# Attention probabilities of every block turned by DMA for heads 0 to 12, and one masked minimum of 1024 columns

## The chip, the cores and the metric

The program runs on the 8 cores of one Trainium2 chip, without collectives: cores 0 to 3 share the first of two sequences, cores 4 to 7 the second, and each core produces 256 of the 1024 rows of its sequence. The metric is the device time of the slowest core in microseconds. TensorE (PE) multiplies, VectorE (DVE), ScalarE (ACT) and GpSimd (POOL) do the element-wise work, SyncE (SP) issues the transfers.

## What is computed

Four residual layers on x of shape (2, 1024, 256), each on the layer-normalised x: a linear attention, a gated FFN, a latent causal softmax attention with 16 heads, and the FFN again. The change lies in the third layer:

```python
nq = _rmsnorm(x @ w_cq, q_norm_w)
q_nope = (nq @ w_dq_nope).reshape(b, s, h, d_nope).transpose(0, 2, 1, 3)
q_rope = (nq @ w_dq_rope).reshape(b, s, h, d_rope).transpose(0, 2, 1, 3)
nkv = _rmsnorm(x @ w_ckv, kv_norm_w)
...
scores = jnp.einsum('bhqd,bhkd->bhqk', q, k) * attn_scale
causal = jnp.tril(jnp.ones((s, s), dtype=bool))
scores = jnp.where(causal[None, None], scores, -jnp.inf)
probs = jax.nn.softmax(scores, axis=-1)
out = jnp.einsum('bhqk,bhkd->bhqd', probs, v)
out = out.transpose(0, 2, 1, 3).reshape(b, s, h * d_v)
return out @ w_proj
```

## The kernel before

A core owns two tiles of 128 query rows. Tile 0 lies in the first half of the sequence and sees 512 keys, of which a mask takes the later ones; tile 1 lies in the second half and sees 1024 keys, the first 512 of them without a mask. The projections are absorbed, so that keys and queries of a head are 128 wide and values 64 wide. Scores are stored negated, so the softmax starts from a minimum.

`latent_attention_and_ffn` writes out the instructions of each engine by hand; every engine goes through its own list in order and waits on semaphores. One head h goes as follows.

- TensorE, `scores(h, i)` (L1646): three matmuls of 512 columns for tile 0, six for tile 1, into PSUM. Tile 1 has two pairs of banks (`pair0`, `pair1`), used by turns, so head h waits until head h-2 has left its pair; tile 0 has one bank.
- VectorE, `whole_half` (L1359) and `masked_half` (L1365): the minimum of the unmasked 512 columns of tile 1, then the masked 512 columns with that as their start; for tile 0 the masked 512 columns.
- ScalarE, `exps` (L1514): the exponential and its row sums. Tile 1 stays in PSUM, tile 0 goes to SBUF (`wide`).
- The probabilities must be transposed (turned) to be multiplied with the values, as an fp16 value and an fp16 remainder. For tile 1, ScalarE writes the fp16 rows (`probs_rows_hi`, L1537), VectorE the remainder (`probs_rows_lo`, L1382, which frees the pair), and SP has each turned by one DMA transpose of 8 blocks of 128 x 128 into `b_p_hi` and `b_p_lo` (L1245). For tile 0, TensorE turns the four blocks in fp32 (`turn_probs`, L1664), ScalarE makes `b_p_hi` of them (`probs_hi`, L1529) and VectorE `b_p_lo` (`probs_lo`, L1376). In the last head TensorE turns both tiles.
- TensorE, `values(h, i)` (L1679): 36 matmuls of 64 columns for both tiles, three heads behind the scores. VectorE divides by the row sums (`keep_output`, L1391).
- TensorE, `query(h + 2)` (L1627), ScalarE `copy_query` (L1506) and GpSimd `split_query` (L1277) prepare the query of a later head.

The turned blocks have three buffers (`PT = 3`), the fp16 rows two: rows of head h wait until those of head h-2 have been turned. These lines of TensorE's loop set the order of a head:

```python
for h in range(H):
    if h >= 1:
        scores(h, 1)
        if h >= 3:
            values(h - 3, 1)
            values(h - 3, 0)
        turn_probs(h - 1, 0)
        scores(h, 0)
    if h + 2 < H:
        query(h + 2)
```

## Time and profile before

| | before |
|---|---|
| median of 3 runs, us | 226.9 (226.68 to 227.49) |
| the profiled execution's own time, us | 227.97 |
| span of its slowest core, us | 226.2 |
| spans of the eight cores, us | 225.0 to 226.2 |
| busy: PE, DVE, ACT, POOL | 93%, 69%, 57%, 41% |
| granted TensorE clock of the slowest core | 0.990 |

The profile follows one execution on every core; rows are those of core 6, one of the slowest. A span runs from the first to the last instruction, so the execution's own time is 1.8 us longer. Shares are means over stages with different limits: in the loop over the heads, from about 134 to 196 us, TensorE and VectorE are both close to full. A row of the timeline gives start and duration; operations overlap a little, so what an operation costs its engine is the distance from its start to the next one's start.

### The profile page before, as it was taken

To read this page: it belongs to the slowest core of one execution; us is meant where nothing else is said; L and a number is where in the kernel's file an instruction comes from. 1 tells how busy PE (TensorE), PEld (TensorE's weight loads), DVE (VectorE), ACT (ScalarE), POOL (GpSimd) and SP (SyncE) were. 2 spreads that over 40 slices of the span, in tenths; PEclk is the share of its full clock that TensorE was granted. 3 is DMA by queue.
4 is the path that set the end of the run, shared out by engine and by line. 5 is a ranking of instruction groups with operands and counts; after the bars stand their busy time and mean duration, and the time that the engine had idled before them with its cause. 6 is when DMAs were issued, how large, how long until landed. Compare 5 with 4: busy or idle time off the path is not lost.

```text
span 226.2 us, 4888 instructions; the slowest of 8 cores (225.0 to 226.2 us)
## 1 busy us (share of the span) xinstructions
PE 210.1 (93%) x1787; PEld 180.8 (80%) x1787; DVE 156.7 (69%) x393; ACT 128.6 (57%) x270; POOL 91.9 (41%) x157
## 2 busy tenths in 40 slices
PE   6769999888999999999999988999999999799994
PEld 6559988686888988887788666888888987699893
DVE  3655321896578365667879679999999999674453
ACT  2532766635534333344375379899899898643351
POOL 4417399443020000900465636775766745102000
PEclk9997999999999999999999999999999999999998
DMA  6979695001993000000000014959969799500001
GB/s 140 271 205 198 122 212 122 2 4 32 313 269 131 0 0 3 0 1 0 4 0 0 3 44 100 135 120 148 91 149 143 83 145 141 116 4 0 3 0 46
DMA packets 54776, 19.80 MB, mean 88 GB/s; under 512 B 44384, under 2 KB 54752, under 8 KB 54752
## 3 DMA queue, kind: packets, MB, share of 16 engines
q1 hardware_dynamic: 54752, 19.49, 44.6%
q8 instruction: 14, 0.23, 0.5%
q14 instruction: 10, 0.08, 0.1%
HBM read 11.36 MB, written 0.26 MB: 51 GB/s over the span
## 4 chain that ended last, share of the span: by engine, by line
DVE 24%; PE 18%; issue 5%; DMA 2%; POOL 1%; ACT 1%; DVEq 0%; POOLq 0%
DVE wide L1387 7%; DVE pair L1371 5%; DVE b_half_min L1362 4%; PE pair L1096 3%; DVE b_p_lo L1379 3%; PE pair L1754 2%; DMA b_p_lo<-wide 2%; PE pair L1611 2%; PE one L759 2%; PE one L1105 2%; PE one L1694 1%; PE pair L772 1%; DVE b_neg_max L1371 1%; DVE wide L1394 1%; PE pair L1600 1%
## 5 line engine op out<-in xcount | busy, mean ns | idle before, releaser
L1660 PE MATMUL pair<-b_kq 128*128 128x512 f32 x144 | 40.3, 405 | 2.2 <-DVE wide L1387 1.8
L1660 PEld LDWEIGHTS pair<-b_kq 128*128 128x128 f32 x144 | 24.7, 189 | 6.7 <-POOL b_kq L1282 1.5
L165 POOL TENSOR_TENSOR ln_var_eps<-ln_mv,eps 128x1 f32<-128x1 f32 (+3 forms) x13 | 2.6, 199 | 57.3 <-DVE ln_mv L158 57.2
L1694 PEld LDWEIGHTS one<-b_v,b_p_hi 128*128 128x128 f16 x384 | 17.4, 98 | 5.3 <-issue 5.3
L1694 PE MATMUL one<-b_v,b_p_hi 128*128 128x64 f16 x384 | 19.1, 193 | 1.4 <-DMA b_p_lo<-wide 1.4
L1525 ACT ACTIVATE pair<-pair,b_neg_max 128x1024 f32<-128x1024 f32 x15 | 16.3, 1088 | 5.8 <-DVE b_neg_max L1371 5.8
L1694 PE MATMUL one<-b_v,b_p_lo 128*128 128x64 f16 x192 | 18.5, 193 | 0.0
L1387 DVE TENSOR_TENSOR wide<-pair,wide 128x1024 f16<-128x1024 f32 x15 | 18.3, 1220 | 0.0
L967 PE MATMUL pair<-f_xt_hi,gu_hi 128*128 128x512 f32 x44 | 17.6, 400 | 0.3 <-ACT f_xt_hi L923 0.3
L930 ACT ACTIVATE f_gate<-pair,gate_s 128x512 f32<-128x512 f32 (+1 forms) x12 | 8.3, 689 | 16.8 <-PE pair L967 16.8
L967 PE MATMUL pair<-f_xt_hi,gu_lo 128*128 128x512 f32 x44 | 17.4, 396 | 0.0
L1694 PEld LDWEIGHTS one<-b_v,b_p_lo 128*128 128x128 f16 x192 | 17.0, 98 | 0.0
L873 DVE SCALAR_TENSOR_TENSOR f_hid<-pair,up_s,f_gate 128x512 f32<-128x512 f32 (+1 forms) x12 | 9.0, 748 | 9.5 <-ACT f_gate L930 9.5
L1544 ACT ACTIVATE wide<-pair 128x1024 f16<-128x1024 f32 x15 | 15.4, 1024 | 0.0
L933 ACT ACTIVATE f_h_hi<-f_hid 128x512 fp32r<-128x512 f32 (+1 forms) x12 | 7.6, 631 | 12.8 <-DVE f_hid L873 12.8
L1371 DVE CUSTOM_DVE_ANT_0 pair<-pair,mask,b_half_min 128x512 f32<-128x512 f32 x16 | 12.1, 759 | 2.7 <-PE pair L1660 0.5
L982 PE MATMUL one<-dn_hi,f_h_hi 128*128 128x256 f32 x48 | 13.5, 287 | 0.1
L967 PE MATMUL pair<-f_xt_lo,gu_hi 128*128 128x512 f32 x44 | 13.5, 395 | 0.0
L1290 POOL TENSOR_TENSOR b_r_sum<-b_row_sum,b_minus_one 128x2 f32<-128x2 f32 x16 | 11.1, 697 | 5.6 <-ACT wide L1525 5.6
L1280 POOL CAST b_kq<-b_q_raw 128x256 fp32r<-128x256 f32 x14 | 5.6, 399 | 19.1 <-ACT b_q_raw L1511 19.1
L982 PE MATMUL one<-dn_lo,f_h_hi 128*128 128x256 f32 x48 | 13.2, 281 | 0.0
L1525 ACT ACTIVATE wide<-pair,b_neg_max 128x512 f32<-128x512 f32 (+1 forms) x17 | 12.1, 711 | 1.0 <-DVE b_neg_max L1371 1.0
(221 smaller groups left out, 625.7 us busy)
## 6 DMA issues: line engine op xcount, KB each, us to landing
wide<-in_w_proj SPq DMA_DIRECT2D x1, 2048.0 KB, 13.7
wide<-in_w_dq_nope_t SPq DMA_DIRECT2D x1, 1536.0 KB, 8.1
x_res<-in_x SPq DMA_DIRECT2D x3, 256.0 KB, 6.6
wide<-in_gate_t SPq DMA_DIRECT2D x2, 320.0 KB, 6.3
wide<-in_up_t SPq DMA_DIRECT2D x2, 320.0 KB, 4.3
wide<-in_down_t SPq DMA_DIRECT2D x1, 640.0 KB, 6.1
w_dk<-in_w_dk_nope_t SPq DMA_DIRECT2D x1, 512.0 KB, 9.6
w_dv<-in_w_dv_t SPq DMA_DIRECT2D x1, 512.0 KB, 11.3
```

The costliest lines, as they stand in the source:

```text
L873: nc.vector.scalar_tensor_tensor(out=hid[rows, t % 2, :], in0=up[rows, :], scalar=L.up_s[rows, t:t + 1], in1=gate[rows, t % 2, :], op0=ALU ...
L930: nc.scalar.activation(gate[to, t % 2, :], g_b[t % 2][rows, :], ACT.Silu, scale=L.gate_s[rows, t:t + 1]).then_inc(gated, 1)
L967: mm = nc.tensor.matmul(dst, wt[:, kk, w], xt[:, kk, chunk(c)], start=(part == 0 and kk == 0 and n == 0), stop=(part == 1 and kk == KD - 1))
L982: mm = nc.tensor.matmul(y_of(i), h[:, t, i * P:(i + 1) * P], w[:, t, :], start=(t == 0 and n == 0 and i % 2 == 0), stop=(t == FT and n == ...
L1290: nc.gpsimd.tensor_tensor(r_sum[:, h % PT, :], row_sum[:, h % PT, :], minus_one[:, :], ALU.pow).then_inc(r_sum_done, 1)
L1362: nc.vector.tensor_reduce(half_min[:, h % 2:h % 2 + 1], s_b[1][h % 2][:, 0, :], AX_X, ALU.min).then_inc(half_min_done, 1)
L1371: nc.vector.tensor_tensor_reduce(out=s, in0=s, in1=L.mask[:, :, :].rearrange("p r n -> p (r n)"), scale=1.0, scalar=half_min[:, h % 2:h % ...
L1387: nc.vector.tensor_tensor(rows_lo[:, h % 2, :], s_b[1][h % 2].rearrange("p a n -> p (a n)"), rows_hi[:, h % 2, :], ALU.subtract).then_inc( ...
L1525: nc.scalar.activation(dst, src, ACT.Exp, scale=-1.0, bias=neg_max[:, h % 2, i:i + 1], accum_out=row_sum[:, h % PT, i:i + 1]).then_inc(exp ...
L1544: nc.scalar.activation(rows_hi[:, h % 2, :], s_b[1][h % 2].rearrange("p a n -> p (a n)"), ACT.Copy).then_inc(rows_hi_done, 1)
L1660: mm = nc.tensor.matmul(s_b[i][h % 2][:, a, :], q[:, h % 2, own], keys[:, a * CH:(a + 1) * CH], start=(n == 0), stop=(n == len(terms) - 1))
L1694: mm = nc.tensor.matmul(dst, pr[:, h % PT, first_block[i] + k, :], v16[:, k, v:v + RKV], start=(k == 0 and n == 0), stop=(k == last and n ...
```

## The change

- The mask has 1024 columns, the first 512 of them zero. For tile 1 the two VectorE operations become one masked minimum of 1024 columns (`masked`), which waits for all six score matmuls; `whole_half` and its semaphore go.
- For heads 0 to 12 tile 0 goes the way of tile 1: its exponential stays in PSUM, ScalarE writes fp16 rows of 512 columns, VectorE their remainder, and each DMA transpose turns 12 blocks in place of 8. TensorE's four transposes, `probs_hi` and `probs_lo` are left for tile 0 of heads 13 and 14 and for head 15. `BY_PE` is 13.
- Tile 0's scores get a second bank. On TensorE `values(h - 3)` goes behind `query(h + 2)`, on VectorE `keep_output(h - 3)` behind the remainder of tile 0, and on ScalarE `copy_query` and the rows of tile 1 ahead of tile 0's exponential.

```diff
+    L.nc.vector.memset(L.mask[:, 0:OWN_STEP, :], 0.0)
...
-        s_b = [[L.banks[4].unsqueeze(1)] * 2, [L.pair[0][:, :, :], L.pair[1][:, :, :]]]
+        s_b = [[L.banks[4].unsqueeze(1), L.banks[6].unsqueeze(1)], [L.pair[0][:, :, :], L.pair[1][:, :, :]]]
...
+        BY_PE = LAST - 2
...
-                    sp.wait_ge(rows_done, h + 1)
-                    sp.dma_start_transpose(turned[:, h % PT, at, :], rows[:, h % 2, :]).then_inc(signal[h % 2], 16)
+                    sp.wait_ge(rows_done[1], h + 1)
+                    if h < BY_PE:
+                        sp.wait_ge(rows_done[0], h + 1)
+                    n = BLOCKS if h < BY_PE else TPB
+                    sp.dma_start_transpose(turned[:, h % PT, 0:n, :], rows[:, h % 2, 0:n * P]).then_inc(signal[h % 2], 16)
...
-            def masked_half(h, i):
+            def masked(h, i):
 
                 dve.wait_ge(s_done[i], (i + 1) * (h + 1))
...
+                s = s_b[i][h % 2].rearrange("p a n -> p (a n)")
+                mask = L.mask[:, (1 - i) * OWN_STEP:, :].rearrange("p r n -> p (r n)")
+                nc.vector.tensor_tensor_reduce(out=s, in0=s, in1=mask, scale=1.0, scalar=MASKED,
                                                op0=ALU.add, op1=ALU.min, accum_out=neg_max[:, h % 2, i:i + 1]
                                                ).then_inc(max_done[i], 1)
...
             for h in range(1, H):
-                whole_half(h)
-                masked_half(h, 1)
-                probs_rows_lo(h - 1)
+                masked(h, 1)
+                probs_rows_lo(h - 1, 1)
+                masked(h, 0)
+                if h - 1 < BY_PE:
+                    probs_rows_lo(h - 1, 0)
+                else:
+                    probs_lo(h - 1, GROUPS - 1)
                 if h >= 3:
                     keep_output(h - 3)
-                masked_half(h, 0)
-                probs_lo(h - 1, GROUPS - 1)
...
-                if h >= 1 and i == 0:
-                    pe.wait_ge(exp_done[0], h)
+                if i == 0 and h >= BY_PE + 2:
+                    pe.wait_ge(exp_done[0], h - 1)
                 elif h >= 2:
-                    pe.wait_ge(rows_lo_done, h - 1)
+                    pe.wait_ge(rows_lo_done[i], h - 1)
...
             for h in range(H):
                 if h >= 1:
                     scores(h, 1)
-                    if h >= 3:
-                        values(h - 3, 1)
-                        values(h - 3, 0)
-                    turn_probs(h - 1, 0)
+                    if h > BY_PE:
+                        turn_probs(h - 1, 0)
                     scores(h, 0)
                 if h + 2 < H:
                     query(h + 2)
+                if h >= 3:
+                    values(h - 3, 1)
+                    values(h - 3, 0)
```

VectorE, one head in the middle of the loop, with the semaphores each operation waits for. `ISA` is the masked minimum (the row without columns behind it reads its result), `b_half_min` the minimum of the unmasked half, `wide<-pair,wide` the remainder of the fp16 rows, `wide<-one,b_r_sum` the kept output. Before:

```order
L1362 TENSOR_REDUCE b_half_min<-pair 128x1 [waits b_s1_done]
L1371 ISA pair,b_neg_max<-pair,mask,b_half_min 128x512 [waits b_half_min_done,b_s1_done]
L1371 ISA b_neg_max 128x1
L1387 TENSOR_TENSOR wide<-pair,wide 128x1024 [waits b_lo1_turned,b_rows_hi_done]
L1394 TENSOR_TENSOR wide<-one,b_r_sum 128x2x64 [waits b_r_sum_done,b_pv_done]
L1371 ISA pair,b_neg_max<-pair,mask 128x512 [waits b_s0_done]
L1371 ISA b_neg_max 128x1
L1379 TENSOR_TENSOR b_p_lo<-one,b_p_hi 128x512 [waits b_p_hi_done]
```

And the same head now:

```order
L1371 ISA pair,b_neg_max<-pair,mask 128x1024 [waits b_s1_done]
L1371 ISA b_neg_max 128x1
L1389 TENSOR_TENSOR wide<-pair,wide 128x1024 [waits b_lo0_turned,b_rows_hi1_done]
L1371 ISA one,b_neg_max<-one,mask 128x512 [waits b_s0_done]
L1371 ISA b_neg_max 128x1
L1389 TENSOR_TENSOR wide<-pair,wide 128x512 [waits b_lo0_turned,b_rows_hi0_done]
L1395 TENSOR_TENSOR wide<-one,b_r_sum 128x2x64 [waits b_r_sum_done,b_pv_done]
```

Seven rows stand where eight stood; the kept output is now the last of a head, and the remainder of tile 0 has taken the place of `b_p_lo`.

TensorE, from tile 0's transposes to the values of a head in the middle of the loop (`pair<-b_kq` are scores, `b_mh` the query, `b_v` the values). Before:

```order
L1675 MATMUL one<-ident,wide 128x128 [waits b_p_lo_done,b_exp0_done]
L1675 MATMUL one<-ident,wide 128x128 x3
L1660 MATMUL pair<-b_kq 128x512 [waits b_exp0_done,b_q_lo_done]
L1660 MATMUL pair<-b_kq 128x512 x2
L1643 MATMUL pair<-b_nq_hi,b_mh_hi 128x256 [waits b_q_copied,b_mh_done]
L1643 MATMUL pair<-b_nq_hi,b_mh_lo 128x256
L1643 MATMUL pair<-b_nq_lo,b_mh_hi 128x256
L1643 MATMUL pair<-b_nq_hi,b_mh_hi 128x256
L1643 MATMUL pair<-b_nq_hi,b_mh_lo 128x256
L1660 MATMUL pair<-b_kq 128x512 [waits b_rows_lo_done,b_q_lo_done]
L1660 MATMUL pair<-b_kq 128x512 x5
L1694 MATMUL one<-b_v,b_p_hi 128x64 [waits b_lo0_turned,b_hi0_turned,b_o_kept]
```

And now:

```order
L1663 MATMUL pair<-b_kq 128x512 [waits b_rows_lo1_done,b_q_lo_done]
L1663 MATMUL pair<-b_kq 128x512 x5
L1663 MATMUL pair<-b_kq 128x512 [waits b_rows_lo0_done,b_q_lo_done]
L1663 MATMUL pair<-b_kq 128x512 x2
L1646 MATMUL pair<-b_nq_hi,b_mh_hi 128x256 [waits b_q_copied,b_mh_done]
L1646 MATMUL pair<-b_nq_hi,b_mh_lo 128x256
L1646 MATMUL pair<-b_nq_lo,b_mh_hi 128x256
L1646 MATMUL pair<-b_nq_hi,b_mh_hi 128x256
L1646 MATMUL pair<-b_nq_hi,b_mh_lo 128x256
L1697 MATMUL one<-b_v,b_p_hi 128x64 [waits b_lo1_turned,b_hi1_turned,b_o_kept]
```

The transposes are gone, the values stand behind the query, and the first score matmul of tile 1 still waits for the remainder of tile 1's rows.

ScalarE at the end of the loop, now: the rows begin with the exponential of head 14 and end with the `b_p_hi` of tile 0 of head 14 (`b_row_sum` marks an exponential, `wide<-pair` alone the fp16 rows).

```order
L1525 ACTIVATE pair,b_row_sum<-pair,b_neg_max 128x1024 [waits b_r_sum_done,b_max1_done]
L1543 ACTIVATE wide<-pair 128x1024 [waits b_hi0_turned,b_exp1_done]
L1533 ACTIVATE b_p_hi<-pair 128x512 [waits b_pv_done,b_pt_done]
L1525 ACTIVATE wide,b_row_sum<-pair,b_neg_max 128x512 [waits b_r_sum_done,b_max0_done]
L1525 ACTIVATE wide,b_row_sum<-pair,b_neg_max 128x1024 [waits b_r_sum_done,b_max1_done]
L1533 ACTIVATE b_p_hi<-pair 128x512 [waits b_pv_done,b_pt_done]
```

The fp16 rows of head 14 now stand ahead of the `b_p_hi` of head 13; before, they stood behind it.

## Rows read from the trace of the kernel before

**Rows 1.** Timeline of VectorE, one head (start us, us, engine, line, operation).

```profile
155.29 1.22 DVE L1387 TENSOR_TENSOR wide<-pair,wide 128x1024 f16<-128x1024 f32 x1
156.43 0.28 DVE L1394 TENSOR_TENSOR wide<-one,b_r_sum 128x128 f32<-128x128 f32 x1
156.69 0.70 DVE L1371 CUSTOM_DVE_ANT_0 pair<-pair,mask 128x512 f32<-128x512 f32 x1
...
157.31 0.69 DVE L1379 TENSOR_TENSOR b_p_lo<-one,b_p_hi 128x512 f16<-128x512 f32 x1
157.97 0.69 DVE L1362 TENSOR_REDUCE b_half_min<-pair 128x1 f32<-128x512 f32 x1
158.81 0.76 DVE L1371 CUSTOM_DVE_ANT_0 pair<-pair,mask,b_half_min 128x512 f32<-128x512 f32 x1
...
159.49 1.22 DVE L1387 TENSOR_TENSOR wide<-pair,wide 128x1024 f16<-128x1024 f32 x1
```

**Rows 2.** Timeline of TensorE over the same head, without query and values.

```profile
157.08 1.54 PE L1660 MATMUL pair<-b_kq 128*128 128x512 f32 x6
...
159.52 0.64 PE L1675 MATMUL one<-ident,wide 128*128 128x128 f32 x4
159.91 0.94 PE L1660 MATMUL pair<-b_kq 128*128 128x512 f32 x3
...
161.27 0.40 PE L1660 MATMUL pair<-b_kq 128*128 128x512 f32 x1
```

**Rows 3.** Timeline of ScalarE over the same head; in brackets the idle time before.

```profile
155.47 1.09 ACT L1525 ACTIVATE pair<-pair,b_neg_max 128x1024 f32<-128x1024 f32 x1 [0.32 <-DVE b_neg_max L1371]
...
156.57 0.59 ACT L1534 ACTIVATE b_p_hi<-one 128x512 f16<-128x512 f32 x1
...
158.31 1.02 ACT L1544 ACTIVATE wide<-pair 128x1024 f16<-128x1024 f32 x1
```

**Rows 4.** Timeline of the first heads: VectorE and TensorE where one waited for the other.

```profile
127.71 0.96 PE L1660 MATMUL pair<-b_kq 128*128 128x512 f32 x3 [0.43 <-DVE b_kq L1350]
...
128.71 0.70 DVE L1371 CUSTOM_DVE_ANT_0 pair<-pair,mask 128x512 f32<-128x512 f32 x1 [0.80 <-PE pair L1660]
...
134.84 1.22 DVE L1387 TENSOR_TENSOR wide<-pair,wide 128x1024 f16<-128x1024 f32 x1
...
136.21 1.62 PE L1660 MATMUL pair<-b_kq 128*128 128x512 f32 x6 [1.31 <-DVE wide L1387]
```

**Rows 5.** Timeline of the loop's start, VectorE, ScalarE and GpSimd.

```profile
126.78 0.68 DVE L1362 TENSOR_REDUCE b_half_min<-pair 128x1 f32<-128x512 f32 x1
...
127.37 0.54 DVE L1350 TENSOR_TENSOR b_kq<-pair,b_kq 128x128 fp32r<-128x128 f32 x2
...
133.34 0.68 DVE L1362 TENSOR_REDUCE b_half_min<-pair 128x1 f32<-128x512 f32 x1
133.44 0.48 ACT L1511 ACTIVATE b_q_raw<-pair,row_scale 128x256 f32<-128x256 f32 x1
...
134.46 0.73 POOL L1282 TENSOR_TENSOR b_kq<-b_q_raw,b_kq 128x256 fp32r<-128x256 f32 x1
```

**Rows 6.** Waits over the whole span: total us, times, longest us.

```profile
ACT f_gate L930 <- PE pair L967: 16.8, 11, 3.0
```

**Rows 7.** Chain of waits at the loop's end (start us, us, what).

```profile
190.09 5.28 DMA b_p_lo<-wide
...
195.50 1.21 PE one L1694 x36
...
203.62 3.89 PE pair L1754 x34
```

**Rows 8.** Transposes of line 1245: issue in ns (min/median/max), time to landing.

```profile
L1245 SPq DMA_TRANSPOSE b_p_hi<-wide x15: 1232/1233/1800, 133.6 to 192.8; - x15
...
DMA to landing us min/median/max: 2.7/3.0/5.6
```

**Rows 9.** Busy time in a window with one transpose; last: clock, DMA share, GB/s.

```profile
139.80:141.00 1.20, 0.78 (x4) 0.68 (x5) 1.18 (x4) 1.20 (x5) 0.37 (x1) 1.00 0.97 219
```

More of the change, by code:

```diff
@@ L90, in emit @@
         L.causal = L.sb("causal", [P, P])
-        L.mask = L.sb("mask", [P, OWN_STEP, P])
+        L.mask = L.sb("mask", [P, 2 * OWN_STEP, P])
         L.diagonal = L.sb("diagonal", [P, OWN_STEP])
@@ L697, in causal_mask @@
 def causal_mask(L):
+    L.nc.vector.memset(L.mask[:, 0:OWN_STEP, :], 0.0)
     for r in range(OWN_STEP):
-        L.nc.vector.scalar_tensor_tensor(out=L.mask[:, r, :], in0=L.ident[:, :], scalar=L.diagonal[:, r:r + 1],
+        L.nc.vector.scalar_tensor_tensor(out=L.mask[:, OWN_STEP + r, :], in0=L.ident[:, :], scalar=L.diagonal[:, r:r + 1],
                                          in1=L.causal[:, :], op0=ALU.mult, op1=ALU.add)
@@ L1167, in latent_attention_and_ffn @@
         o = L.o[:, 0:NOWN * H * RKV].rearrange("p (t n) -> p t n", t=NOWN)
-        rows_hi, rows_lo = (L.o[:, n:n + S].bitcast(F16).rearrange("p (h k) -> p h k", h=2)
-                            for n in (NOWN * H * RKV, NOWN * H * RKV + S))
+        rows_hi, rows_lo = (L.o[:, n:n + ROWS].bitcast(F16).rearrange("p (h k) -> p h k", h=2)
+                            for n in (NOWN * H * RKV, NOWN * H * RKV + ROWS))
         ot_hi = sb("ot_hi", [P, NOWN, KO, P], F32R)
@@ L1238, in _ @@
             for h in range(LAST):
-                at = slice(0, TPB)
                 if h >= PT:
@@ L1378, in probs_lo, with probs_rows_lo @@
                 dve.wait_ge(p_hi_done, counted(h, g))
-                nc.vector.tensor_tensor(p_lo[:, h % PT, blocks, :], pt_b[g].rearrange("p (k n) -> p k n", n=P),
+                nc.vector.tensor_tensor(p_lo[:, h % PT, blocks, :], turned_to(h, g).rearrange("p (k n) -> p k n", n=P),
                                         p_hi[:, h % PT, blocks, :], ALU.subtract).then_inc(p_lo_done, 1)
-            def probs_rows_lo(h):
-                dve.wait_ge(rows_hi_done, h + 1)
+            def probs_rows_lo(h, i):
+                dve.wait_ge(rows_hi_done[i], h + 1)
                 if h >= 2:
                     dve.wait_ge(lo_turned[h % 2], turns(h - 2))
-                nc.vector.tensor_tensor(rows_lo[:, h % 2, :], s_b[1][h % 2].rearrange("p a n -> p (a n)"),
-                                        rows_hi[:, h % 2, :], ALU.subtract
-                                        ).then_inc(rows_lo_done, 1)
+                elif h == 0 and i == 1:
+                    dve.wait_ge(absorbed.c_products, absorbed.NG)
+                at = columns(i)
+                nc.vector.tensor_tensor(rows_lo[:, h % 2, at], s_b[i][h % 2].rearrange("p a n -> p (a n)"),
+                                        rows_hi[:, h % 2, at], ALU.subtract).then_inc(rows_lo_done[i], 1)
             def keep_output(h):
@@ L1420, in _ @@
                     early_query_lo(0)
-            whole_half(0)
             latents_lo(TPB - 2)
             latents_lo(TPB - 1)
-            masked_half(0, 0)
-            masked_half(0, 1)
+            masked(0, 0)
+            masked(0, 1)
             early_query_lo(1)
@@ L1543, in probs_rows_hi @@
                     act.wait_ge(hi_turned[h % 2], turns(h - 2))
-                nc.scalar.activation(rows_hi[:, h % 2, :], s_b[1][h % 2].rearrange("p a n -> p (a n)"), ACT.Copy).then_inc(rows_hi_done, 1)
+                nc.scalar.activation(rows_hi[:, h % 2, columns(i)], s_b[i][h % 2].rearrange("p a n -> p (a n)"), ACT.Copy
+                                     ).then_inc(rows_hi_done[i], 1)
             copy_xt(0)
@@ L1568, in _ @@
                 for i in (0, 1) if h == 0 else (1, 0):
-                    if h >= 1 and i == 0:
+                    if i == 0 and h > BY_PE:
                         probs_hi(h - 1, GROUPS - 1)
+                    exps(h, i)
+                    if h >= 1 and i == 1 and h < LAST:
                         if h + 2 < H:
                             copy_query(h + 2)
-                    exps(h, i)
+                        probs_rows_hi(h, 1)
                 if h == 0:
                     absorbed.keep_outputs_hi(act, absorbed.NG - 1)
-                if h < LAST:
-                    probs_rows_hi(h)
+                    probs_rows_hi(h, 1)
+                if h < BY_PE:
+                    probs_rows_hi(h, 0)
                 if h == 0:
                     copy_query(2)
-            for g in on_pe(LAST):
+            for g in range(GROUPS):
                 probs_hi(LAST, g)
@@ L1689, in values @@
                 for k in range(last + 1):
-                    if k % PER == 0 and (i == 0 or h == LAST):
+                    if k % PER == 0 and (h == LAST or i == 0 and h >= BY_PE):
                         pe.wait_ge(p_lo_done, counted(h, groups_of[i][k // PER]))
```

58 lines of the change are left out of this document (23 added, 35 removed).

## The prediction

> **What bounds the kernel now.** I read the chain of waits first. In the loop over the 16 heads it runs on VectorE and hardly leaves it, so the timeline of VectorE over one head comes next [rows 1]. From one rows_lo subtraction (line 1387) to the next, 155.29 to 159.49, a head takes 4.20 us and VectorE never rests: start to start, 1.14 for rows_lo, 0.26 for the kept output, 0.62 for tile 0's masked minimum, 0.66 for p_lo, 0.84 for the minimum of the unmasked half, 0.68 for the masked half. TensorE over the same head [rows 2] is nearly as full: 157.08 to 161.27 is 4.19, of which the four transposes take 0.39 (159.52 to 159.91). ScalarE [rows 3] waits 0.32 us a head. So two engines share the bound, and a change that relieves both uncovers whatever links them.
>
> **The link.** Scores of head h for tile 1 go into one of two PSUM pairs, and the first of their six matmuls waits until rows_lo of head h-2 has emptied it. VectorE does that rows_lo behind the masked minimum of head h-1, before the change and after it. So there is a loop, once a head: masked minimum (h-1), rows_lo (h-2), six score matmuls (h), masked minimum (h). Its pieces can be read where TensorE did wait [rows 4]: rows_lo at 134.84, the matmuls at 136.21, so 1.37 from start to start (TensorE had been idle 1.31 for it); six matmuls that start after a wait take 1.62; from the end of three matmuls (127.71 + 0.96) to the waiting VectorE (128.71) is 0.04. Before the change, VectorE begins the unmasked half's minimum after three matmuls (1.00 from the start of the first) and the loop is 1.37 + 1.00 + 0.84 + 0.68 = 3.89, under 4.18, so it does not show.
>
> **The change, part by part.**
>
> One masked minimum of 1024 columns. Out: 0.84 + 0.68 = 1.52 a head. In: the form with a constant start, 0.62 at 512 columns [rows 1], plus the price of 512 more columns. That price is what rows_lo at 1024 columns has over p_lo at 512, 1.22 - 0.69 = 0.53 [rows 1]. So 1.15. Bounds: 0.62 if more columns were free, 1.30 as two of the present operations (0.62 + 0.68). I take 1.15, as every VectorE form here that reads PSUM lies on that line.
>
> rows_lo of tile 0 in place of p_lo: both are 512 columns from PSUM less fp16, so the same 0.66. VectorE's own sum is then 1.15 + 1.14 + 0.62 + 0.66 + 0.26 = 3.83 a head, 0.36 less. But the operation of 1024 columns needs all six matmuls. The loop becomes 1.15 + 1.37 + 1.62 + 0.04 = 4.18 a head: as long as now. Nothing of the 0.36 is left; VectorE and TensorE both wait. Bounds for the matmuls: 1.54, as six take when they follow other work [rows 2], gives 4.10; a minimum at 1.30 gives 4.33.
>
> TensorE without the transposes of heads 0 to 12: 4.19 - 0.39 = 3.80, all inside the 4.18. It is worth nothing while the loop stands; without that cover it would be 0.39 a head.
>
> ScalarE: p_hi (512 columns, 0.59) becomes rows_hi of tile 0 with the same shape, moved behind the exponentials. No queue gets longer. The new second bank for tile 0 and the values moved behind the query end inside the same slack of 0.38 on TensorE. GpSimd's list is unchanged.
>
> The start. The first half minimum (126.78) goes from VectorE, and k_lo moves from 127.37 up to it [rows 5]: 0.59 earlier. The masked minimum of head 0 is 0.53 longer, so about 0.1 is left when c_lo ends (133.34, now 133.24). There the half minimum of head 1 goes too: masked 133.24, rows_lo 134.39, scores of head 2 at 135.76. The other condition for these is q_lo of head 2: its copy on ScalarE (133.44) moves 0.1 up and, behind the new rows_hi of tile 0, 0.59 back; GpSimd ended at 134.46 + 0.73, 1.75 after the copy began, so 133.94 + 1.75 = 135.7. I take 135.8, against 136.21 [rows 4]: 0.4 gained.
>
> The zeroing of 512 mask columns on VectorE, in the first FFN near 69 us: not seen at this size; from 0 to the 0.69 of a 512-column operation [rows 1]. Between it and TensorE stands ScalarE, which waited 16.8 us there for TensorE in eleven waits [rows 6]. I take nothing; uncovered, at most 0.7.
>
> The end. Heads 13 and 14 go back to the old path for tile 0, with p_hi of head 13 on ScalarE behind the exponential and rows_hi of head 14. VectorE works in order: p_lo of head 13 waits for it, keep_output(11) stands behind p_lo now (it stood ahead of it), and the masked minimum of head 15 behind that. From the masked minimum of head 14: 1.15, 0.18 to the exponential (155.29 to 155.47), 1.10 for it, 1.02 for rows_hi, 0.59 for p_hi [rows 3], 0.66 and 0.26 [rows 1], and 0.1 for two hand-overs: 5.06, 0.88 over 4.18. Then values(13) needs keep_output(12), behind p_lo of head 14: 1.15 + 0.18 + 1.10 + 0.59 + 0.66 + 0.28 and 0.24 for three hand-overs are 4.2 after the masked minimum of head 15.
>
> The sum: scores of head 2 at 135.8, masked minimum 137.46, twelve heads of 4.18 to head 14 at 187.62, head 15 at 192.68, values(13) at 196.88. Before, values(13) began at 195.50, when the transposed rows of head 13 had landed [rows 7]; behind it TensorE has no gap until 207.5 (203.62 + 3.89), so a delay there goes to the end. 196.9 - 195.5 = **1.4 us longer**. The profiled execution took 227.97 for its span of 226.2; the median without profile is 226.9. The same work lies in both, so I add the difference to the median: **228.3**.
>
> **The transfers.** A transpose of 8 blocks is issued in 1.23 us and lands 3.0 after its issue at the median, 5.6 at most [rows 8]. For 12 blocks the ends are these same numbers and 1.5 times them: 1.85, 4.5, 8.4. I take the upper end for the issue, since there are half again as many blocks to describe: two of 1.85 are 3.7 of 4.18 on SP's queue, which just fits. From rows_lo of tile 0 (3.6 into a head) to the rows_lo two heads on that reuses the buffer (1.15 into it), 2 x 4.18 + 1.15 - 3.6 = 5.9 us are left for landing. The median fits; the latest may not. One window of 1.2 us moved at 219 GB/s, 263 KB, which is one whole transpose [rows 9]; at that rate 12 blocks want 1.8. The Trainium skill, Advanced Engine Details and Errata, section X-Bar Transpose (TRN2), expects 350 to 400 GB/s of transposing transfers. By it 12 blocks would want 1.0 to 1.1 us (an estimate), the transfers would have room to spare, and the rival C below would lose most of its chance; no window here shows that rate, so I keep it.
>
> **The rivals.**
>
> A, other side: VectorE's sum sets the head, 3.83. Then 12 x 0.35 = 4.2 us come off, 224.1. For: the chain lies on VectorE today. Against: the wait of the first score matmul is written in the changed order as before, and [rows 4] shows TensorE idle for it. It decides if the six matmuls and their hand-over take under 1.3 us instead of 1.66. 0.10.
>
> B, no difference: the six matmuls go at 1.54 (loop 4.10), 12 x 0.08 = 1.0 off, or the last two heads do not fall behind (0.88 off): 227.3 to 227.4. For: 1.54 is the usual duration [rows 2]. Against: after a wait it was 1.62. 0.20.
>
> C, slower still: a transfer of 12 blocks lands more than 5.9 us after rows_lo, and VectorE stands at the next rows_lo but one. The latest of 8 blocks took 5.6, so the latest ones here would be 0 to 2.5 us over; five or six such heads at 0.3 are 1.8 us: 230.1. If SP needs over 2.05 per issue the queue itself is the bound, 0.2 us a head for each 0.1. For: the fullest queue of the changed kernel. Against: the median has 1.4 us of room. 0.20.
>
> **How the numbers follow.** The forecast has 0.50; around 228.3 its own terms reach from 227.4 to 229.3. A measurement of this kernel tells about 0.5% from no change, so under 225.8 is faster and over 228.0 slower. Faster: A and a little of B, 0.12. Same: most of B and a third of the forecast, 0.35. Slower: the rest and C, 0.53. The range leaves out A and the upper half of C: 226.4 to 230.1.
>
> **What would show it.** In the trace after: a masked minimum of 1024 columns of 1.23 us with the next operation 1.15 after its start; a head of 4.1 to 4.2; VectorE idle 0.3 a head before that minimum, until TensorE's scores; TensorE idle 0.3 to 0.4 before the first score matmul, until rows_lo; a head of about 5 between the masked minima of heads 14 and 15, with VectorE waiting for p_hi; transposes of 1.85 on SP. The prediction is wrong if the head is near 3.85 (A), if the last interval is no longer than the others (B), or if VectorE or ScalarE wait for a transpose (C).

## The result, and the profile after

The changed kernel takes **229.68 us** (229.59 to 229.90) beside 227.19 for the kernel before in the same comparison: 1.0095 times as long, 95% interval 1.0071 to 1.0118. In a second comparison, further below, the ratio was 1.0080 (1.0060 to 1.0099). So by these ratios it is slower by 1.8 to 2.2 us (the two medians of the first comparison lie 2.5 apart), where the forecast was 1.4 us slower. Some executions of these kernels fall into a slower state, over 13 us longer, and are left out of every figure here.

| | before | after |
|---|---|---|
| median, us | 226.9, again 227.19 | 229.68 |
| the profiled execution's own time, us | 227.97 | 229.61 |
| span of its slowest core, us | 226.2 | 227.9 |
| spans of the eight cores, us | 225.0 to 226.2 | 224.9 to 227.9 |
| busy: PE, DVE, ACT, POOL | 93%, 69%, 57%, 41% | 91%, 67%, 57%, 40% |

Every engine has less to do or as much, and the kernel takes longer. The timeline of VectorE over one head, the answer to [rows 1] (core 2, the slowest; start us, us, engine, line, operation; in brackets the idle time before and what ended it):

```profile
164.12 1.22 DVE L1389 TENSOR_TENSOR wide<-pair,wide 128x1024 f16<-128x1024 f32 x1
165.26 0.69 DVE L1371 CUSTOM_DVE_ANT_0 pair<-pair,mask 128x512 f32<-128x512 f32 x1
...
165.86 0.69 DVE L1389 TENSOR_TENSOR wide<-one,wide 128x512 f16<-128x512 f32 x1
166.47 0.28 DVE L1395 TENSOR_TENSOR wide<-one,b_r_sum 128x128 f32<-128x128 f32 x1
167.15 1.23 DVE L1371 CUSTOM_DVE_ANT_0 pair<-pair,mask 128x1024 f32<-128x1024 f32 x1 [0.40 <-PE pair L1663]
...
168.30 1.22 DVE L1389 TENSOR_TENSOR wide<-pair,wide 128x1024 f16<-128x1024 f32 x1
```

A head is 164.12 to 168.30, 4.18 us, as before. The masked minimum of 1024 columns takes 1.23, its successor starts 1.15 later, and the 0.40 that VectorE has saved stands ahead of it as a wait for TensorE. TensorE over the same head, the answer to [rows 2]:

```profile
165.49 1.63 PE L1663 MATMUL pair<-b_kq 128*128 128x512 f32 x6 [0.22 <-DVE wide L1389]
166.95 0.84 PE L1663 MATMUL one<-b_kq 128*128 128x512 f32 x3
...
169.67 2.31 PE L1663 MATMUL pair<-b_kq 128*128 128x512 f32 x9 [0.22 <-DVE wide L1389]
```

Each waits for the other: the rows' remainder at 164.12, the six score matmuls 1.37 later, the masked minimum 1.66 after those, the next remainder 1.15 after it, 4.18 together. In the waits over the whole span (total us, times, longest) that is the first pair of rows below; the last two are a transpose that came late once, for TensorE and for VectorE:

```profile
DVE pair L1371 <- PE pair L1663: 6.3, 15, 0.6
PE pair L1663 <- DVE wide L1389: 3.9, 12, 1.3
...
PE one L1697 <- DMA b_p_lo<-wide: 0.6, 1, 0.6
...
DVE wide L1389 <- DMA b_p_lo<-wide: 0.5, 1, 0.5
```

Of such waits the profile before (core 6) has one of TensorE, at the values of head 13, and none of VectorE:

```profile
PE one L1694 <- DMA b_p_lo<-wide: 1.4, 1, 1.4
```

The chain of waits (start us, us, what) shows where time goes beside the loop; it answers to [rows 7]:

```profile
153.46 6.40 DMA b_p_lo<-wide
...
159.99 1.21 PE one L1697 x36
...
188.05 0.06 DVE pair L1371
...
191.53 0.60 ACT b_p_hi L1533
192.16 0.04 DVE b_p_lo L1378
...
192.77 0.28 DVE wide L1395
193.05 1.14 DVE pair L1371
...
196.62 0.29 DVE wide L1395
...
196.95 1.22 PE one L1697 x36
```

First, a remainder that lands 6.4 us after its issue holds this core for 0.6 us. Second, the end: the masked minimum of head 14 starts at 188.05, the chain goes through ScalarE's `b_p_hi` of head 13, `b_p_lo`, a kept output, and only then comes the masked minimum of head 15, at 192.97 on VectorE's timeline, 4.92 later. The values of head 13 start at 196.95, 3.98 after that.

The parts on all cores follow from four moments of each core: the first transposes of the third layer (L1600 before, L1603 after), the 1024-column remainder that stands right behind the masked minimum of head 15, the first values of head 13, and the end of the span. The remainder is the same operation in both kernels; the minimum itself is not, as the merged one starts earlier and lasts longer (1.15 us to its successor, 0.68 for the masked half). The means of eight cores, in us from the first of these; the columns named "again" are the second profiled executions of the same two kernels (e11 and e12 below):

| | before | before again | after | after again |
|---|---|---|---|---|
| remainder behind the minimum of head 15 | 86.65 | 86.60 | 87.45 | 87.29 |
| first values of head 13 | 89.14 | 88.58 | 90.30 | 90.14 |
| end of the span | 119.94 | 119.27 | 121.22 | 121.16 |

Up to this remainder the change costs 0.7 to 0.8 us in the mean, 0.6 on cores where no transpose is late. The first remainder of the loop comes 0.5 earlier (28.0 against 28.5), but the next three intervals lose that again (4.17, 4.18 and 4.17 us where the kernel before has 4.01, 4.01 and 4.05), and the last interval takes 4.91 instead of 4.12. From the remainder to the values of head 13 the change costs 0.4 to 0.9, behind them 0.1 to 0.3. Together that is 1.3 between the first profiles and 1.9 between the second. The distance between the two is the kernel before: its first profiled execution was a late one, of which more below.

### The profile page after: what moved, and what is told of

Its sections match the earlier page's. It is cut to its first block, busy times and chain, and to the rows that moved or that the text cites. A ratio compares the mean times of both kernels' runs of the same rounds, so it can differ in the third digit from the quotient of the medians.

```text
span 227.9 us, 4753 instructions; the slowest of 8 cores (224.9 to 227.9 us)
## 1 busy us (share of the span) xinstructions
PE 207.9 (91%) x1735; PEld 179.2 (79%) x1735; DVE 153.4 (67%) x378; ACT 129.1 (57%) x270; POOL 91.7 (40%) x157
## 4 chain that ended last, share of the span: by engine, by line
PE 28%; DVE 12%; issue 7%; DMA 3%; ACT 1%; DVEq 0%; POOLq 0%; POOL 0%; ACTq 0%; SPq 0%
PE pair L1663 9%; DVE wide L1389 6%; PE pair L1097 4%; DVE pair L1371 3%; DMA b_p_lo<-wide 3%; PE pair L1758 3%; PE pair L1614 2%; PE one L1697 2%; PE one L760 2%; PE one L1106 2%; PE pair L773 1%; PE pair L1603 1%; DVE b_neg_max L1371 1%; PE pair L1626 1%; PE pair L1768 1%
## 5 line engine op out<-in xcount | busy, mean ns | idle before, releaser
L1663 PE MATMUL pair<-b_kq 128*128 128x512 f32 x120 | 32.3, 405 | 4.2 <-DVE wide L1389 3.9
L1371 DVE CUSTOM_DVE_ANT_0 pair<-pair,mask 128x1024 f32<-128x1024 f32 (+1 forms) x24 | 25.2, 1051 | 6.3 <-PE pair L1663 6.3
L1663 PEld LDWEIGHTS pair<-b_kq 128*128 128x128 f32 x120 | 21.1, 188 | 9.5 <-issue 4.7
L1525 ACT ACTIVATE pair<-pair,b_neg_max 128x1024 f32<-128x1024 f32 (+1 forms) x22 | 21.0, 954 | 7.2 <-DVE b_neg_max L1371 7.2
L1389 DVE TENSOR_TENSOR wide<-pair,wide 128x1024 f16<-128x1024 f32 (+1 forms) x22 | 23.1, 1050 | 0.5 <-DMA b_p_lo<-wide 0.5
L1543 ACT ACTIVATE wide<-pair 128x1024 f16<-128x1024 f32 (+1 forms) x22 | 19.4, 888 | 0.4 <-DMA b_p_hi<-wide 0.2
L881 DVE TENSOR_TENSOR f_h_lo<-f_hid,f_h_hi 128x512 fp32r<-128x512 f32 x10 | 8.2, 819 | 6.3 <-ACT f_h_hi L934 6.3
```

The lines of the kernel that those rows point to most:

```text
L1371: nc.vector.tensor_tensor_reduce(out=s, in0=s, in1=mask, scale=1.0, scalar=MASKED, op0=ALU.add, op1=ALU.min, accum_out=neg_max[:, h % 2, i ...
L1389: nc.vector.tensor_tensor(rows_lo[:, h % 2, at], s_b[i][h % 2].rearrange("p a n -> p (a n)"), rows_hi[:, h % 2, at], ALU.subtract).then_in ...
L1525: nc.scalar.activation(dst, src, ACT.Exp, scale=-1.0, bias=neg_max[:, h % 2, i:i + 1], accum_out=row_sum[:, h % PT, i:i + 1]).then_inc(exp ...
L1543: nc.scalar.activation(rows_hi[:, h % 2, columns(i)], s_b[i][h % 2].rearrange("p a n -> p (a n)"), ACT.Copy).then_inc(rows_hi_done[i], 1)
L1663: mm = nc.tensor.matmul(s_b[i][h % 2][:, a, :], q[:, h % 2, own], keys[:, a * CH:(a + 1) * CH], start=(n == 0), stop=(n == len(terms) - 1))
```

## The experiments

My theory: the loop from masked minimum to remainder, scores and masked minimum keeps a head at 4.18, the order of the last heads costs about 1.4, and late transfers are a small extra. Rivals: the transfers of 12 blocks are the loss; the merged minimum is the loss; or VectorE's own sum sets the head. All times are medians beside the kernel before in the same comparison; the ratio is to it.

| run | median us | ratio | 95% interval |
|---|---|---|---|
| e1, end reordered | 228.84 | 1.0045 | 1.0025 to 1.0066 |
| e2, remainder in halves | 227.23 | 0.9984 | 0.9961 to 1.0008 |
| e3, two minima again | 228.84 | 1.0069 | 1.0036 to 1.0102 |
| e4, minimum alone | 227.21 | 0.9988 | 0.9963 to 1.0014 |
| e5, transposes of 8 blocks | 229.15 | 1.0092 | 1.0068 to 1.0115 |
| e6, e2 and the end | 227.22 | 1.0011 | 0.9983 to 1.0039 |
| e7, e6 with head 13 by DMA | 226.99 | 0.9997 | 0.9973 to 1.0020 |
| e8, three buffers of rows | 226.93 | 0.9995 | 0.9973 to 1.0018 |
| e9, e6 with the end filled | 226.30 | 0.9939 | 0.9918 to 0.9960 |
| e10, e8 with the end filled | 226.14 | 0.9937 | 0.9914 to 0.9961 |
| e11, before again | 227.37 | 0.9995 | 0.9981 to 1.0010 |
| e12, after again | 229.31 | 1.0080 | 1.0060 to 1.0099 |

### e1: the end

```diff
-                    if i == 0 and h > BY_PE:
+                    if i == 1 and h > BY_PE:
                         probs_hi(h - 1, GROUPS - 1)
                     exps(h, i)
```

> The changed kernel with one edit: on ScalarE, for heads 14 and 15, the fp16 copy of tile 0's turned blocks of the head before stands ahead of tile 1's exponential, no longer behind the exponential and the fp16 rows. Theory (the end costs, the transfers hardly do): the interval between the masked minima of tile 1 of heads 14 and 15 falls from 5.0 to about 4.2 us, the first values of head 13 still start 3.9 to 4.0 us behind the second of them, and everything after is 0.8 us earlier: 228.9 us against 229.7. Rival 1 (late transfers set the slowest core): the interval shrinks as well, but head 13's values then wait for a transpose, and less than 0.4 us is won: 229.3 or more. Rival 2 (the end waits for something else, TensorE's transposes of head 13): the interval stays near 5.0 and the time at 229.7.

The interval between the last two masked minima fell from 4.91 to between 4.25 and 4.28 on all cores, the values of head 13 came 3.83 behind in place of 3.98, and the time is 228.84, as expected. So 0.8 us of the loss was one ScalarE copy that stood behind an exponential and the rows of another head.

### e2: opening the loop

```diff
...
-                at = columns(i)
-                nc.vector.tensor_tensor(rows_lo[:, h % 2, at], s_b[i][h % 2].rearrange("p a n -> p (a n)"),
-                                        rows_hi[:, h % 2, at], ALU.subtract).then_inc(rows_lo_done[i], 1)
+                for a in range(i + 1):
+                    at = slice((first_block[i] + a * PER) * P, (first_block[i] + (a + 1) * PER) * P)
+                    nc.vector.tensor_tensor(rows_lo[:, h % 2, at], s_b[i][h % 2][:, a, :],
+                                            rows_hi[:, h % 2, at], ALU.subtract).then_inc(rows_lo_done[i], 1)
...
                 for a in (a for a in halves if a <= i):
+                    if i == 1 and h >= 2:
+                        pe.wait_ge(rows_lo_done[i], 2 * (h - 2) + a + 1)
...
```

> The changed kernel with one edit: VectorE's remainder of tile 1's rows (1024 columns) is written in two operations of 512, one for each PSUM bank, and the first three score matmuls of the head two on wait for the first of them alone, the last three for the second. Theory (the loop from masked minimum to rows, score matmuls and masked minimum sets the head at 4.18): the loop falls to about 3.7, VectorE's own sum rises by 0.17 to 4.0 and sets the head, so 12 heads win 0.18 each and the time is about 2.1 us lower, 227.5; TensorE's wait for the rows is near zero and VectorE's wait for TensorE too. Rival 1 (the transfers set the loss): a shorter head leaves them 0.4 us less, more cores wait for them, and the time stays at 229 or above. Rival 2 (VectorE's sum sets the head already): the head grows by 0.17 and the time is 231.5.

VectorE of core 3, one head (columns as above):

```profile
156.04 1.28 DVE L1390 TENSOR_TENSOR wide<-pair,wide 128x512 f16<-128x512 f32 x2
157.24 0.69 DVE L1371 CUSTOM_DVE_ANT_0 one<-one,mask 128x512 f32<-128x512 f32 x1
...
157.84 0.69 DVE L1390 TENSOR_TENSOR wide<-pair,wide 128x512 f16<-128x512 f32 x1
158.44 0.28 DVE L1396 TENSOR_TENSOR wide<-one,b_r_sum 128x128 f32<-128x128 f32 x1
158.93 1.23 DVE L1371 CUSTOM_DVE_ANT_0 pair<-pair,mask 128x1024 f32<-128x1024 f32 x1 [0.20 <-PE pair L1666]
```

The two halves cost 1.20 in place of 1.14, so VectorE does more, and yet the heads go by in 3.8 and 4.05 by turns, 3.97 in the mean of the eleven intervals from head 3 on (core 3), in place of 4.18. The time is 2.4 us under the changed kernel, a little more than expected, for one wait that is shorter by half an operation. The loop did set the head; VectorE's sum did not. Nor does that sum, expected at 4.0, set the head now: by these rows it is at most 3.84 (the 4.04 of this head less 0.20 of waiting), and on core 3 VectorE still waits five times in the loop for TensorE. What sets 3.97 is not shown.

### e3: two minima, transfers as changed

```diff
...
+                if i == 1:
+                    dve.wait_ge(s_done[1], 2 * h + 1)
+                    nc.vector.tensor_reduce(half_min[:, h % 2:h % 2 + 1], s_b[1][h % 2][:, 0, :], AX_X, ALU.min
+                                            ).then_inc(half_min_done, 1)
...
```

> The changed kernel with tile 1's minimum again in two VectorE operations (the unmasked 512 columns after three matmuls, then the masked 512 with that as their start); the transfers stay as changed. Theory: the loop is 3.89 but VectorE's own sum is 4.20 again, so a head stays at 4.18 to 4.20, VectorE has no idle time in the loop, and the time is 229.5 to 230.3: the merged minimum has saved VectorE time that nothing used. Rival 1 (the merged minimum's wait for all six matmuls is what lost the time): 227 to 228. Rival 2 (the transfers): 229.7 with no change of the waits for them.

The head was 4.04 to 4.05, not 4.18 to 4.20; the expectation missed. VectorE of core 4:

```profile
158.53 0.69 DVE L1398 TENSOR_TENSOR wide<-pair,wide 128x512 f16<-128x512 f32 x1
159.13 0.28 DVE L1404 TENSOR_TENSOR wide<-one,b_r_sum 128x128 f32<-128x128 f32 x1
159.33 0.68 DVE L1372 TENSOR_REDUCE b_half_min<-pair 128x1 f32<-128x512 f32 x1
160.16 0.76 DVE L1379 CUSTOM_DVE_ANT_0 pair<-pair,mask,b_half_min 128x512 f32<-128x512 f32 x1
...
160.83 1.22 DVE L1398 TENSOR_TENSOR wide<-pair,wide 128x1024 f16<-128x1024 f32 x1
```

It never waits there, so its own sum is 4.05: the kept output holds it for 0.20 instead of 0.26 and the remainder of tile 0 for 0.60, where `b_p_lo`, of the same shape, took 0.66 [rows 1]. The 0.06 at either place were not work. In the kernel before, the next operation there started as soon as its scores were done: those of tile 0 ended at 159.91 + 0.94 = 160.85 [rows 2], and VectorE went on 0.04 later, which is the hand-over of [rows 4]:

```profile
160.89 0.70 DVE L1371 CUSTOM_DVE_ANT_0 pair<-pair,mask 128x512 f32<-128x512 f32 x1
```

The half minimum follows its three matmuls at the same distance, head after head. So before the change VectorE waited a little for TensorE at both places, although no row calls it idle, and TensorE's 4.19 [rows 2] set the head. With the DMA part in place, then, the old two minima, which ask for only three score matmuls at first, are 0.13 a head faster than the merged one. The time did not show all of it: the last interval rose to 5.26, and on six cores the part behind the values of head 13 rose from 30.9 to between 32.0 and 32.6. On these six, and on neither of the other two (30.6), TensorE's granted clock fell at that place. Busy time in two windows of core 4 (last: clock, DMA share, GB/s):

```profile
190.00:193.00 3.00, 1.29 (x37) 1.10 (x36) 2.98 (x7) 2.41 (x5) 0.00 (x0) 1.00 0.31 70
193.00:197.00 4.00, 3.79 (x47) 3.80 (x48) 0.59 (x3) 0.69 (x3) 0.69 (x1) 0.57 0.27 59
```

Of the two levels, 2.4 and 1.2 GHz, TensorE had the lower one for most of the second window, after it had waited 1.92 us for a kept output at 193.21; the 36 matmuls of the values took 2.08 us there (1.21 to 1.22 elsewhere). On core 0 it waited 1.93 and kept the full clock (1.00 in the same two windows), so the wait alone does not decide it. In the changed kernel the wait at this place is 1.56 and no core lost its clock there.

### e4: the minimum alone

```diff
...
-                whole_half(h)
-                masked_half(h, 1)
+                masked(h, 1)
...
```

> The kernel before with the one masked minimum of 1024 columns alone; tile 0 is turned by TensorE in every head and each transpose moves 8 blocks, as before. Theory (this part costs nothing; the end of the DMA part and some late transfers do): a head is 4.18 to 4.2, the loop starts about 0.4 us earlier, the end has its old order, and the time is 226.5 to 227.3, no difference from before; the 2.5 us then lie in the DMA part. Rival (the minimum over 1024 columns lengthens the head): each head is 4.3 or more and the time 228.5 or more.

As expected: 227.21, heads of 4.19, the last interval 4.18. VectorE waits 0.42 ahead of the merged minimum here too (core 4):

```profile
160.84 1.23 DVE L1365 CUSTOM_DVE_ANT_0 pair<-pair,mask 128x1024 f32<-128x1024 f32 x1 [0.42 <-PE pair L1651]
```

The merged minimum alone neither wins nor loses. The loss lies in the rest of the change and, as e3 shows, in how the merged minimum goes with it: here TensorE with its transposes needs 4.19 in any case, and without them the merged minimum keeps the head at 4.18.

### e5: smaller transfers

```diff
-                    n = BLOCKS if h < BY_PE else TPB
+                    n = TPB
...
-                        mm = nc.tensor.matmul(dst, pr[:, h % PT, first_block[i] + k, :], v16[:, k, v:v + RKV],
+                        mm = nc.tensor.matmul(dst, pr[:, h % PT, (first_block[i] if h >= BY_PE else 0) + k, :], v16[:, k, v:v + RKV],
```

> The changed kernel with transposes of 8 blocks instead of 12; tile 0's four blocks of heads 0 to 12 are left out, and its values are multiplied with the first blocks of tile 1 instead, so the output of tile 0 is not the reference's. Every instruction, wait and engine order is the changed kernel's. Theory (the loop and the end cost most, late transfers of 12 blocks add some on the slowest core): a head stays 4.18 and the last interval 4.9; the issue of head 5's first transpose, 2.3 to 3.6 us on all eight cores now, falls toward 1.2; the intervals of 4.3 to 5.1 between masked minima, on four of eight cores now, go, and the time is 0.4 to 0.8 lower, 228.9 to 229.3. Rival 1 (late transfers are the whole loss): 227 to 228. Rival 2 (those intervals have another cause): they stay, and the time stays at 229.7.

Intervals over 4.25 between masked minima fell from four of eight cores (4.32 to 5.05) to one (4.50). The mean from the layer's start to the end is 121.03, against 121.22 and 121.16. The time, 229.15, lies in the expected range, but its ratio cannot be told from the changed kernel's. Late transfers are real and worth 0.1 to 0.2 us in the mean; they are not the loss.

### e6, e7, e8: both edits, and room for the transfers

e6 is e2 with e1's edit and, for head 15, `keep_output(h - 3)` ahead of tile 0's remainder; e7 sets `BY_PE` one higher; e8 is e7 with three buffers for the rows (and one in place of two for the tile 0 exponentials that TensorE still turns).

```diff
+                if h == LAST:
+                    keep_output(h - 3)
                 if h - 1 < BY_PE:
...
-        BY_PE = LAST - 2
+        BY_PE = LAST - 1
```

> The kernel of e2 (tile 1's remainder in two halves, scores waiting for one bank each) with the edit of e1 at the end, and with the kept output of head 12 ahead of tile 0's remainder of head 14 on VectorE. Theory: the three add up: 227.3 less 0.7 for the interval between the masked minima of heads 14 and 15 (4.9 to about 4.2) less 0.6 for the values of head 13, which start 3.3 after the second of them instead of 3.9: 226.0, about 0.6% under the kernel before. Rival (late transfers set the slowest core): with a head of 3.94 the waits for transposes of 0.4 to 0.9 us on most cores remain, the shortened end is eaten up by the wait for head 13's transposes, and the time is 226.6 to 227.3.

> The kernel of e6 with tile 0 of head 13 turned by DMA as well, so that TensorE turns head 14's and head 15's alone. Theory: the interval between the masked minima of heads 14 and 15 is then about 3.9, 0.3 under e6; but 12 blocks of head 13 are issued 3.6 us behind head 14's masked minimum and land 3.7 later, 3.4 behind head 15's, when its values would start anyway: 225.7 to 226.2. Rival (the transfer is later than that): the values of head 13 wait for it, and the time is 226.3 or more.

> The kernel of e7 with three buffers for the fp16 rows in place of two, so that rows of head h wait for the transposes of head h-3 and no longer for those of head h-2. Theory (a late transpose holds VectorE by the rows' buffer and TensorE by the values, both at about the same time): VectorE's waits for transposes go, those of the values stay and cost less, 0.1 to 0.4 us: 0.2 to 0.5 under e7. Rival 1 (the values' wait is the one that decides): no difference from e7. Rival 2 (there is no cost of late transfers): no difference either, and no wait for transposes in either trace.

All three missed: the edits did not add up. In e6 the values of head 13 did start 3.3 behind the last minimum, but then TensorE stood at those of head 14 on two cores (core 3 below):

```profile
190.53 0.23 PE L1702 MATMUL one<-b_v,b_p_hi 128*128 128x64 f16 x2 [0.63 <-DVE wide L1396]
194.12 0.22 PE L1702 MATMUL one<-b_v,b_p_hi 128*128 128x64 f16 x2 [1.02 <-DMA b_p_lo<-wide]
```

The part behind the values of head 13 grew from 30.9 to as much as 32.6 in e6 (31.4 in the mean). In e7, where head 13's 12 blocks stand in the queue ahead of head 14's, all eight cores wait there for 1.2 to 1.6, and the part is 32.2 to 32.8. The landing that the old, longer end had hidden became the bound. e8's third buffer made no difference that can be told from e7, its first rival.

### e9, e10: work in place of the wait

```diff
-            values(H - 2, 1)
-            values(H - 2, 0)
...
                 mm.then_inc(ot_done, 1)
+            values(H - 2, 1)
+            values(H - 2, 0)
             values(H - 1, 1)
```

> The kernel of e6 with one edit at the end: the values of head 14 stand behind TensorE's transposes of the first 14 heads' output, no longer ahead of them, so that TensorE has work while head 14's transposed rows land. In e6 the values of head 14 waited for them on some cores (1.0 us on core 3, 0 on core 4), and the part from the values of head 13 to the end took 30.9 to 32.6 us. Theory (the end's gain was taken by this landing): the wait goes, that part is 30.9 to 31.0 on every core, and the median is 0.4 to 0.8 under e6's: 226.4 to 226.8. Rival (the end waits for something else as well): the part stays above 31.3 on some cores and the median stays at 227.0 to 227.3.

> The kernel of e8 (three buffers of rows, tile 0 of head 13 by DMA) with the edit of e9. In e7 and e8 head 14's transposes queue behind head 13's of 12 blocks, and the part from the values of head 13 to the end took 32.2 to 32.8 us on all cores. Theory: the 1.4 us of transposes of the output cover most of that, the part falls to 31.0 to 31.4, and the median to 225.4 to 226.0, 0.6 to 0.9% under the kernel before. Rival (late transfers on single cores decide the slowest of eight): the mean of the cores falls by over 1 us, the slowest by half of that or less, and the median stays at 226.3 or more.

The chain of e9 (core 4) now has TensorE's transposes of the output, L1770, where the wait was:

```profile
192.08 1.22 PE one L1702 x36
193.31 0.91 PE pair L1683 x8
194.21 0.44 PE one L1683 x4
194.65 1.53 PE pair L1770 x14
196.18 1.06 PE one L1702 x36
...
197.27 0.30 DVE wide L1396
```

The wait for the landing is gone; 0.4 us for a kept output (197.27) has come instead, so the last part is 31.4 to 31.9 on the cores of e9 and not 31.0. Their mean, 31.5, is no shorter than the 31.4 of e6, whose profiled execution was the fastest of its twelve (226.06). So e9's time came out as expected, 226.30, but not by the part that it was reckoned from. The spans of all executions say more: in the mean of its executions a core of e6 takes 223.6 and the slowest core 225.7, of e9 223.4 and 224.5 (the kernel before 224.5 and 225.6 beside e6, 224.6 and 225.9 beside e9). What e9 shortens is the slowest core. In e10 the part is 31.4 to 32.4, where e7's was 32.2 to 32.8; its 226.14 is 0.1 more than expected. At 0.9939 and 0.9937 of the kernel before these two are the only ones that beat it clear of the noise, by 0.6%; the changed kernel they beat by about 1.4%.

### e11, e12: the two kernels again

> The kernel before once more, unchanged, for a second profiled execution of it. Its first one took 227.97 us, 0.8 over the median of the runs, and values of head 13 started at 195.50 on core 6. Theory (that execution was a late one, in the layers ahead and in its last transposes): from the first transposes of the third layer to the end a core takes 119.3 to 119.6 us here against 119.5 to 120.4 there, and the loop is the same, 4.19 a head. Rival (it was typical): 119.5 to 120.4 again.

> The changed kernel once more, unchanged, beside the others on this chip. Theory (a head of 4.18, an end that is 1.7 us longer, a start that is 0.5 earlier, and late transfers on single cores): 229.0 to 229.9, 0.8 to 1.1% over the kernel before; from the first transposes of the third layer to the end 120.9 to 121.1 us on cores without a late transfer, 0.1 to 0.9 more on the others, and the late one in the eighth interval between masked minima again, under the long issue of head 5's transpose. Rival (the late transfers of the first profile were chance): they come at other places or not at all, with the time unchanged.

The changed kernel repeats its time, within the expected range, and its parts (table above), and its late transposes sit in the eighth interval again (4.78, 4.47 and 4.26 on three cores). The kernel before does not: the last masked minimum comes at the same 85.9, but its end is 0.7 earlier in the mean (118.7 to 120.2 a core, so neither expected range holds on every core). Its TensorE at the first values of head 13, on core 1 and on core 2:

```profile
194.79 0.22 PE L1694 MATMUL one<-b_v,b_p_hi 128*128 128x64 f16 x2 [1.51 <-DMA b_p_lo<-wide]
...
192.73 0.23 PE L1694 MATMUL one<-b_v,b_p_hi 128*128 128x64 f16 x2 [0.37 <-DVE wide L1394]
```

Where the transposes are in time, only a kept output holds these values, 2.15 after the last minimum; where they are late it is up to 3.3. In the first profiled execution all eight cores waited for them, 2.84 to 3.53. Two cores of the second did not.

That the first execution was a late one shows in the spans too. In it a core took 225.6 us in the mean; over the 88 other executions of the kernel before it is 224.5. The ten of the changed kernel have 226.5, so the change costs a core about 2 us.

## Why the prediction came out as it did

- **The link: right; the bound before: half right.** A head was to stay at 4.18 by 1.15 + 1.37 + 1.62 + 0.04; measured 1.15 + 1.37 + 1.66 = 4.18. e2 shows that this loop sets the head: shortening it alone gave 2.4 us. VectorE's sum after the change was put at 3.83 and is 3.78 (4.18 less the 0.40 of waiting). Rival A, that this sum sets the head, is out. But before the change VectorE was said never to rest, with 4.20 of its own; it had 4.05 (e3), and TensorE's 4.19 was the bound.
- **TensorE's transposes worth nothing: right while the loop stands.** e4 keeps them and has the same head. With the loop opened (e2, e3) their absence is used: both heads lie under the 4.19 that TensorE took before.
- **The start: right.** 0.4 earlier was forecast; on core 4 the remainder of head 0 lies 28.01 after the layer's start, against 28.45 before. The zeroing of the mask was put at nothing; the layer itself starts no later, at 105.0 and 105.2 us in the mean of the cores against 105.6 and 105.7.
- **The order of the end: right, its sizes a little high.** 5.06 was forecast for the last interval and 4.2 for the values behind it; measured 4.92 and 3.98. e1 took the first back by 0.65. Rival B is out with it: the last interval did grow, and the six matmuls took 1.63, not 1.54.
- **The anchor: this step failed.** The sum was set against the values of head 13 at 195.50 in the one profiled execution, and its difference carried over to the median as if that execution were like the others. But 195.50 was the landing of a transpose that took 5.28 [rows 7], where the median was 3.0 [rows 8], on one of the two slowest cores; e11 shows these values 0.56 earlier in the mean of eight cores. The kernel before usually ends earlier than the row said (224.5 us a core against the 225.6 of that execution, e11), so the change costs 1.6 there, not 1.2 as between the first two profiles. A part of this was luck: the forecast put these values at 196.88, which is 90.5 behind the layer's start on that core (106.36), and they come at 90.1 to 90.3, so the ends sized too high made up for some of the late anchor.
- **The rigid tail: nearly.** A delay at the values was to reach the end unchanged. From them to the end the first executions show 0.1 more after the change, the second 0.3. Of this I have no cause.
- **The transfers: hit in kind, too dear in size.** The issue of 12 blocks was taken at 1.85 and is 1.41 at the median; landing was bounded by 4.5 at the median and is 3.7 (core 2). The latest landing before, 5.6, was that of core 6; other cores of the same profile reach 6.3. Rival C's late ones happen, on three or four of eight cores, for 0.1 to 0.9 us, and cost 0.1 to 0.2 in the mean (e5), not 1.8. I had argued their chance from a rate of 219 GB/s [rows 9]. The Trainium skill, Advanced Engine Details and Errata, section X-Bar Transpose (TRN2), expects 350 to 400 GB/s. A stretch full of transposes measured about 290 here (last section), below that. The rate was beside the point: what came late had stood still.

Nothing of the forecast's sign hung on the missed step, but of its size about 0.5 us did.

## What to carry to other kernels

An operation merged to save its engine time can ask for more inputs before it starts; where it closes a loop over two engines, add up the loop with the new wait before counting the saving, and if it binds, hand a buffer over in halves. A wait for a transfer at the end of a stage is a poor anchor: look at the same moment on every core, and in more than one execution, before taking one core's row as the kernel's usual state. An engine without idle rows can still be waiting: where an operation starts one hand-over behind the other engine's end in every head, the other engine sets the pace. When the last part of a stage is shortened, ask which landing it had hidden, and put work of the waiting engine there.

## What the runs showed of the hardware that was not expected

Transposes sometimes stand still. SP's timeline on core 2 of the changed kernel (start, us; each row is one issue):

```profile
153.46 1.41 SPq L1252 DMA_TRANSPOSE b_p_lo<-wide  x1
155.00 3.37 SPq L1252 DMA_TRANSPOSE b_p_hi<-wide  x1
158.47 1.97 SPq L1252 DMA_TRANSPOSE b_p_lo<-wide  x1
160.54 1.29 SPq L1252 DMA_TRANSPOSE b_p_hi<-wide  x1
```

And the DMA view of the same core from 154.5 to 158.5, in 40 slices of 0.1 us (busy tenths, GB/s), with its queues (packets, MB, share; q8 and q14 carry instructions):

```profile
DMA  0289999900000500000000000000002999999999
GB/s 0 54 205 271 274 274 189 28 0 0 0 0 0 164 0 0 0 0 0 0 0 0 0 8 8 10 10 8 10 10 44 269 289 292 289 292 287 289 292 344
...
q1 hardware_dynamic: 1573, 0.40, 120.1%
q8 instruction: 1, 0.02, 1.5%
q14 instruction: 1, 0.01, 0.5%
```

After 0.6 us of the remainder's blocks almost nothing moves for over two microseconds, with one instruction packet (q8) in between, and the issue of the next transpose is long for as long. In both profiles of the changed kernel the eleventh transpose took 2.3 to 3.6 us to issue on all 16 cores; with 8 blocks (e5) the same one took 1.6 to 2.8 and its neighbours 1.2, so it does not need 12 blocks to stand still. The instruction packet is there more often than chance would have it: a core has five q8 packets in the loop, and in the two profiles of the changed kernel 38 of 480 issues took over 2.1 us; 36 of these meet a q8 packet, against 65 of the other 442. That the packet is the cause is not shown, as no run moved one.

Also unexpected: on cores without a late transpose the way from the layer's start to the last masked minimum repeats within 0.1 us (86.00 to 86.07 in both profiles of the changed kernel), so that up to there the spread between cores comes from where the layer starts and from transposes that land late. And TensorE's clock fell after the longest wait at the end of the loop (e3, 1.92 us), on six cores and not on all.
